# A two-layer graph kernel: normalisation and low parts moved from GpSimd to VectorE, h in fp16 parts

## The edit

Z of the first layer is computed on VectorE for all sixteen batches, z of the second for batches 0, 1, 14 and 15, and the low parts of the probabilities of batches 14 and 15. GpSimd negates the mean, so that z is an addition and a multiplication. The first layer's reciprocal standard deviation carries a factor of 4096, h is split into fp16 parts, the mask is read as the upper fp16 half of its fp32 1.0 (1.875), and the two weights of the first convolution are scaled once to undo both factors. The lists of all engines are ordered anew.

```diff
+Z1_ON_DVE = (0, 1, 2, 3, 4, 5, 6, 7, 8, 9, 10, 11, 12, 13, 14, 15,)
+Z2_ON_DVE = (0, 1, 14, 15,)
+LO_ON_DVE = (56, 57, 58, 59, 60, 61, 62, 63,)
...
-        h_hi = ring("h_hi", 2, [TILES, DIM], F32R)
-        h_lo = ring("h_lo", 2, [TILES, DIM], F32R)
+        h_hi = ring("h_hi", 2, [TILES, DIM], F16)
+        h_lo = ring("h_lo", 2, [TILES, DIM], F16)
...
             def rstd1_of(b):
                 pool.wait_ge(s_mv1, b + 1)
-                nc.gpsimd.tensor_scalar(var_eps1[b % 2][:], mean_var1[b % 2][:, :, 1], LN_EPS, None,
-                                        ALU.add).then_inc(s_vareps1, 1)
+                nc.gpsimd.tensor_scalar(neg_mean1[b % 2][:], mean_var1[b % 2][:, :, 0], -1.0, None, ALU.mult)
+                nc.gpsimd.tensor_scalar(var_eps1[b % 2][:], mean_var1[b % 2][:, :, 1], LN_EPS,
+                                        1.0 / (H_SCALE * H_SCALE), ALU.add, ALU.mult).then_inc(s_vareps1, 1)
...
             def rstd2_of(b):
 
                 pool.wait_ge(s_mv2, b + 1)
+                nc.gpsimd.tensor_scalar(neg_mean2[b % 2][:], mean_var2[b % 2][:, :, 0], -1.0, None, ALU.mult)
...
                 for t in range(TILES):
                     last = nc.gpsimd.tensor_scalar(z2[:, t, :], x2_kept[:, b, t, :],
-                                                   mean_var2[b % 2][:, t, 0:1], rstd2[b % 2][:, t:t + 1],
-                                                   ALU.subtract, ALU.mult)
+                                                   neg_mean2[b % 2][:, t:t + 1], rstd2[b % 2][:, t:t + 1],
+                                                   ALU.add, ALU.mult)
                 last.then_inc(s_z2, 1)
...
+            def scale_w():
+
+
+                dve.wait_ge(s_weights, WEIGHTS * 16)
+                nc.vector.tensor_scalar(w_root1_sb[:], w_root1_sb[:], 1.0 / H_SCALE, None, ALU.mult)
+                nc.vector.tensor_scalar(w_rel1_sb[:], w_rel1_sb[:], 1.0 / (1.875 * H_SCALE), None,
+                                        ALU.mult).then_inc(s_wscaled, 1)
...
+            def z1_of(b):
+                if b >= 2:
+                    dve.wait_ge(s_hlo, b - 1)
+                    dve.wait_ge(s_zT, b - 1)
+                dve.wait_ge(s_x[b % 4], arrivals(b, 4))
+                dve.wait_ge(s_rstd1, b + 1)
+                for t in range(TILES):
+                    last = nc.vector.tensor_scalar(z1[b % 2][:, t, :], x_in[b % 4][:, t, :],
+                                                   neg_mean1[b % 2][:, t:t + 1], rstd1[b % 2][:, t:t + 1],
+                                                   ALU.add, ALU.mult)
+                last.then_inc(s_z1_dve, 1)
...
+            def z2_of(b):
...
+            def prob_lo_of(b, t):
...
-                aggregate(gnn_a, (h_hi[b % 2], h_lo[b % 2]), mask[b % 4], s_agg1)
+                aggregate(gnn_a, (h_hi[b % 2], h_lo[b % 2]), mask[b % 4][:].bitcast(F16)[:, :, 1:2 * NODES:2], s_agg1)
```

More of the change, by code:

```diff
@@ L186, in tile_no, with done, z1_done, z2_done @@
             return b * TILES + t
+        def done(i, s_pool, s_dve, on_dve):
+            before = sum(k <= i for k in on_dve)
+            return (s_dve, before) if i in on_dve else (s_pool, i + 1 - before)
+        def z1_done(b):
+            return done(b, s_z1, s_z1_dve, Z1_ON_DVE)
+        def z2_done(b):
+            return done(b, s_z2, s_z2_dve, Z2_ON_DVE)
+        def prob_lo_done(n):
+            return done(n, s_problo, s_problo_dve, LO_ON_DVE)
         def wait_alone(eng, s_held, *waits):
@@ new lines, in _ @@
+            store(0); transpose_of(1, 2); transpose_of(1, 3); transpose_of(2, 0); transpose_of(2, 1)
+            load_adj(8, 0); load_adj(8, 1); load_adj(8, 2); load_adj(8, 3); load_x(8); transpose_of(2, 2)
+            transpose_of(2, 3); transpose_of(3, 0); transpose_of(3, 1); store(1); load_x(9); load_adj(9, 0)
+            load_adj(9, 1); load_adj(9, 2); load_adj(9, 3); transpose_of(3, 2); transpose_of(3, 3); store(2)
+            transpose_of(4, 0); transpose_of(4, 1); transpose_of(4, 2); load_x(10); load_adj(10, 0)
@@ new lines, in _ @@
+            load_adj(13, 1); load_adj(13, 2); store(5); load_adj(13, 3); load_x(13); transpose_of(7, 3)
+            transpose_of(8, 0); store(6); transpose_of(8, 1); load_x(14); store(7); transpose_of(8, 2)
+            transpose_of(8, 3); transpose_of(9, 0); transpose_of(9, 1); load_adj(14, 0); load_adj(14, 1)
+            load_adj(14, 2); load_x(15); transpose_of(9, 2); transpose_of(9, 3); load_adj(14, 3)
+            load_adj(15, 0); store(8); store(9); load_adj(15, 1); load_adj(15, 2); load_adj(15, 3)
@@ new lines, in _ @@
+            transpose_of(10, 0); transpose_of(10, 1); transpose_of(10, 2); transpose_of(10, 3)
+            transpose_of(11, 0); transpose_of(11, 1); transpose_of(11, 2); transpose_of(11, 3)
+            transpose_of(12, 0); store(10); transpose_of(12, 1); transpose_of(12, 2); transpose_of(12, 3)
+            transpose_of(13, 0); transpose_of(13, 1); store(11); transpose_of(13, 2); transpose_of(13, 3)
+            store(12); transpose_of(14, 0); transpose_of(14, 1); transpose_of(14, 2); transpose_of(14, 3)
@@ L268, in _ @@
+            store(13); transpose_of(15, 0); transpose_of(15, 1); transpose_of(15, 2); transpose_of(15, 3)
+            store(14); store(15)
             for i in range(2):
@@ L369, in batch @@
                 for t in range(TILES):
-                    last = nc.gpsimd.tensor_scalar(z2[:, t, :], x2_again[:, t, :], mean_var2[0][:, t, 0:1],
-                                                   rstd2[0][:, t:t + 1], ALU.subtract, ALU.mult)
+                    last = nc.gpsimd.tensor_scalar(z2[:, t, :], x2_again[:, t, :], neg_mean2[0][:, t:t + 1],
+                                                   rstd2[0][:, t:t + 1], ALU.add, ALU.mult)
                 last.then_inc(r_z, 1)
@@ new lines, in _ @@
+            h3T_hi_of(1); g3T_hi_of(1); unmask_of(4, 1); e2_of(2); exp_of(0, 3); h_hi_of(5); t4_of(1, 0)
+            hT_of(4); t4_of(1, 1); y1_hi_of(3); inv_deg_bc_of(4); t4_of(1, 2); t4_of(1, 3); exp_of(1, 0)
+            h3_hi_of(2); exp_of(1, 1); unmask_of(5, 0); h3T_hi_of(2); g3T_hi_of(2); e1T_of(4); unmask_of(5, 1)
+            e2_of(3); exp_of(1, 2); t4_of(2, 0); exp_of(1, 3); inv_deg_bc_of(5); t4_of(2, 1); y1_hi_of(4)
+            t4_of(2, 2); t4_of(2, 3); hT_of(5); unmask_of(6, 0); exp_of(2, 0); h3_hi_of(3); exp_of(2, 1)
@@ new lines, in _ @@
+            h_hi_of(6); g3T_hi_of(3); h3T_hi_of(3); e1T_of(5); unmask_of(6, 1); e2_of(4); exp_of(2, 2)
+            exp_of(2, 3); t4_of(3, 0); t4_of(3, 1); y1_hi_of(5); inv_deg_bc_of(6); h_hi_of(7); exp_of(3, 0)
+            t4_of(3, 2); hT_of(6); t4_of(3, 3); h3_hi_of(4); unmask_of(7, 0); exp_of(3, 1); h3T_hi_of(4)
+            g3T_hi_of(4); e1T_of(6); unmask_of(7, 1); e2_of(5); t4_of(4, 0); exp_of(3, 2); exp_of(3, 3)
+            t4_of(4, 1); t4_of(4, 2); inv_deg_bc_of(7); unmask_of(8, 0); hT_of(7); y1_hi_of(6); exp_of(4, 0)
@@ new lines, in _ @@
+            exp_of(4, 1); t4_of(4, 3); h3_hi_of(5); h_hi_of(8); unmask_of(8, 1); h3T_hi_of(5); g3T_hi_of(5)
+            exp_of(4, 2); e2_of(6); inv_deg_bc_of(8); e1T_of(7); t4_of(5, 0); exp_of(4, 3); exp_of(5, 0)
+            t4_of(5, 1); t4_of(5, 2); y1_hi_of(7); unmask_of(9, 0); hT_of(8); exp_of(5, 1); t4_of(5, 3)
+            h_hi_of(9); h3_hi_of(6); exp_of(5, 2); h3T_hi_of(6); g3T_hi_of(6); unmask_of(9, 1); e1T_of(8)
+            e2_of(7); inv_deg_bc_of(9); t4_of(6, 0); exp_of(5, 3); exp_of(6, 0); t4_of(6, 1); t4_of(6, 2)
@@ new lines, in _ @@
+            t4_of(8, 1); t4_of(8, 2); hT_of(11); y1_hi_of(10); exp_of(8, 0); h3_hi_of(9); exp_of(8, 1)
+            h_hi_of(12); t4_of(8, 3); g3T_hi_of(9); h3T_hi_of(9); e2_of(10); e1T_of(11); exp_of(8, 2)
+            t4_of(9, 0); exp_of(8, 3); inv_deg_bc_of(12); t4_of(9, 1); hT_of(12); t4_of(9, 2); y1_hi_of(11)
+            unmask_of(12, 0); t4_of(9, 3); exp_of(9, 0); exp_of(9, 1); h3_hi_of(10); unmask_of(12, 1)
+            h3T_hi_of(10); g3T_hi_of(10); e1T_of(12); h_hi_of(13); e2_of(11); exp_of(9, 2); exp_of(9, 3)
@@ L531, in _ @@
+            exp_of(13, 3); t4_of(14, 0); t4_of(14, 1); t4_of(14, 2); exp_of(14, 0); exp_of(14, 1); h3_hi_of(15)
+            t4_of(14, 3); unmask_of(15, 1); g3T_hi_of(15); h3T_hi_of(15); exp_of(14, 2); exp_of(14, 3)
+            t4_of(15, 0); t4_of(15, 1); t4_of(15, 2); exp_of(15, 0); exp_of(15, 1); t4_of(15, 3); exp_of(15, 2)
+            exp_of(15, 3)
             h3T, g_k = hT, [a1T, e1T, agg1T, agg2T]
@@ L693, in mean_var2_of @@
                 last.then_inc(s_mv2, 1)
+            def z2_of(b):
+                if b >= 1:
+                    dve.wait_ge(s_h3lo, b)
+                dve.wait_ge(s_x2, b + 1)
+                dve.wait_ge(s_rstd2, b + 1)
+                for t in range(TILES):
+                    last = nc.vector.tensor_scalar(z2[:, t, :], x2_kept[:, b, t, :],
+                                                   neg_mean2[b % 2][:, t:t + 1], rstd2[b % 2][:, t:t + 1],
+                                                   ALU.add, ALU.mult)
```

(88 more changed lines are left out.)

356 lines of the change are left out of this document (122 added, 234 removed).

## The program it belongs to

```python
def conv(x, w_rel, w_root, b):
    out = jnp.einsum('bnd,de->bne', x, w_root) + b
    for r in range(R):
        agg = jnp.einsum('bij,bid->bjd', masks[r], x) / deg[r]
        out = out + jnp.einsum('bjd,de->bje', agg, w_rel[r])
    return out
...
h = jnp.maximum(_layernorm(x, axis=-1), 0.0)
x = x + _L0_gnn_ref(h, ...)      # conv, elu, conv, elu; masks from adj == 1
h = jnp.maximum(_layernorm(x, axis=-1), 0.0)
x = x + _L1_gnn_ref(h, adj, ...) # e_k = leaky_relu((h * a_k) @ h.T), chosen by adj, softmax, @ h
```

## Baseline

| | |
|---|---|
| time, median of 3 runs | 338.54 us (337.28 to 340.24) |
| profiled execution, its own time | 334.0 us |
| its span | 331.9 us |
| mean granted TensorE clock | 0.956 |
| busy: TensorE | 284.4 us (86%) |
| busy: VectorE | 252.2 us (76%) |
| busy: GpSimd | 234.8 us (71%) |
| busy: ScalarE | 230.5 us (69%) |

### Profiler output for the unedited kernel

One profiled execution on the slowest core, in us unless ns is written; L12 is line 12 of the kernel. 1 busy time (PEld: TensorE's weight loads), 2 busy tenths in 40 slices (PEclk: granted clock), 3 DMA queues, 4 the chain that ended last, 5 costly groups with the idle time before them and its releaser, 6 DMA issues.

```text
span 331.9 us, 7420 instructions
## 1 busy us (share of the span) xinstructions
PE 284.4 (86%) x2234; PEld 221.4 (67%) x2234; DVE 252.2 (76%) x836; ACT 230.5 (69%) x403; POOL 234.8 (71%) x263
## 2 busy tenths in 40 slices
PE   8578979799989896997999799899889898966852
PEld 7356656777858685784787678668668676844542
DVE  3675886688989895787879798689698887785452
ACT  2655266797779785776977795888677896676640
POOL 3798439786978687796877659599969556766250
PEclk9799999799999997999999999999999999989676
DMA  7947102475737657369619283685483364264445
GB/s 225 309 138 247 32 16 51 111 177 129 159 64 165 156 138 139 74 165 281 116 32 237 54 204 93 129 219 116 80 193 63 64 113 80 67 125 91 82 96 116
DMA packets 95036, 42.71 MB, mean 129 GB/s; under 512 B 69906, under 2 KB 86804, under 8 KB 94996
## 3 DMA queue, kind: packets, MB, share of 16 engines
q1 hardware_dynamic: 93696, 41.96, 53.5%
q10 hardware_dynamic: 1300, 0.27, 0.4%
HBM read 21.24 MB, written 4.19 MB: 77 GB/s over the span
## 4 chain that ended last, share of the span: by engine, by line
PE 24%; POOL 22%; DMA 13%; issue 12%; ACT 8%; SPq 4%; DVE 3%; POOLq 0%; DVEq 0%; ACTq 0%
DMA probT<-prob_parts 12%; POOL z L305 6%; POOL z L325 6%; POOL prob_parts L336 5%; PE gnn_b L898 3%; ACT prob_parts L482 3%; POOL rstd L316 2%; PE score_ps L1002 2%; PE gnn_b L974 2%; PE gnn_b L976 2%; PE score_ps L1004 2%; PE score_ps L1008 2%; PE value_ps L1017 2%; SPq L227 2%; ACT prob L476 2%
## 5 line engine op out<-in xcount | busy, mean ns | idle before, releaser
L336 POOL TENSOR_TENSOR prob_parts<-prob,prob_parts 128x512 f16<-128x512 f32 x64 | 77.4, 1214 | 54.9 <-ACT prob_parts L482 54.0
L305 POOL TENSOR_SCALAR z<-x_in,mean_var,rstd 128x128 f32<-128x128 f32 x64 | 62.1, 983 | 1.2 <-POOL rstd L295 1.2
L325 POOL TENSOR_SCALAR z<-x_kept,mean_var,rstd 128x128 f32<-128x128 f32 x64 | 51.5, 817 | 2.8 <-POOL rstd L316 2.8
L482 ACT ACTIVATE prob_parts<-score,exp_bias 128x512 f16<-128x512 f32 x64 | 45.8, 715 | 9.0 <-DMA probT<-prob_parts 8.7
L1017 PE MATMUL value_ps<-h_hi,probT 128*128 128x130 f16 x256 | 38.0, 228 | 14.5 <-DMA probT<-prob_parts 12.5
L731 DVE CUSTOM_DVE_ANT_0 score<-score_ps,t 128x512 f32<-128x512 f32 x64 | 42.9, 681 | 8.0 <-ACT t L468 7.9
L476 ACT ACTIVATE prob<-score,exp_bias 128x512 f32<-128x512 f32 x64 | 46.0, 718 | 1.2 <-DVE exp_bias L741 0.9
L468 ACT ACTIVATE t<-score_ps 128x512 f32<-128x512 f32 x64 | 36.6, 595 | 13.7 <-PE score_ps L1008 10.4
L1002 PE MATMUL score_ps<-h3T_hi,g3T_hi 128*128 128x512 f32 x64 | 38.7, 605 | 7.2 <-DVE h3T_lo L709 7.2
L1017 PEld LDWEIGHTS value_ps<-h_hi,probT 128*128 128x128 f16 x256 | 25.0, 100 | 23.1 <-DMA probT<-prob_parts 14.3
L1019 PE MATMUL value_ps<-h_lo,probT 128*128 128x130 f16 x256 | 37.7, 226 | 0.0
(11 more groups left out here) (99 smaller groups left out, 736.0 us busy)
## 6 DMA issues: line engine op xcount, KB each, us to landing
adj_in<-in_adj SPq DMA_DIRECT2D x64, 256.0 KB, 3.6
x_in<-in_x SPq DMA_DIRECT2D x16, 256.0 KB, 3.3
out<-y_out SPq DMA_DIRECT2D x16, 256.0 KB, 3.0
probT<-prob_parts SPq DMA_TRANSPOSE x64, 3.1
w_root_sb<-in_L_gnn_w_root ACTq DMA_DIRECT2D x2, 64.0 KB, 3.6
w_rel_sb<-in_L_gnn_w_rel ACTq DMA_DIRECT2D x2, 64.0 KB, 4.1
a_cols<-in_L_gnn_a ACTq DMA_DIRECT2D x4, 0.5 KB, 5.9
b_rows<-in_L_gnn_b ACTq DMA_DIRECT2D x2, 0.5 KB
```

The source lines that it names most:

```text
L305: last = nc.gpsimd.tensor_scalar(z1[b % 2][:, t, :], x_in[b % 4][:, t, :], mean_var1[b % 2][:, t, 0:1], rstd1[b % 2][:, t:t + 1], ALU.subt ...
L325: last = nc.gpsimd.tensor_scalar(z2[:, t, :], x2_kept[:, b, t, :], mean_var2[b % 2][:, t, 0:1], rstd2[b % 2][:, t:t + 1], ALU.subtract, AL ...
L336: nc.gpsimd.tensor_tensor(prob_parts[t % 2][:, NODES:2 * NODES], prob[t % 2][:], prob_parts[t % 2][:, 0:NODES], ALU.subtract).then_inc(s_p ...
L482: nc.scalar.activation(prob_parts[t % 2][:, 0:NODES], score[n % 3][:], ACT.Exp, scale=-1.0, bias=exp_bias[b % 2][:, t:t + 1]).then_inc(s_p ...
```

## On the chip

The kernel now needs 2.9% less time.

| | before | changed |
|---|---|---|
| time, median | 337.91 us (336.01 to 340.24, 4 runs) | 328.29 us (327.87 to 335.9, 4 runs) |
| ratio | | 0.971, 95% interval 0.963 to 0.979 |
| profiled execution | 334.0 us, span 331.9 us | 328.19 us, span 326.2 us |

The kernel is faster by 2.9%. Executions of one kernel scatter by up to 12.7 us here, the longest of them at a low granted TensorE clock, and ratios leave such executions out. The profiled execution of before is shorter than the four that were timed, so the two traces differ by 5.7 us, and only these can be followed in them.

What follows compares the result with a forecast made beforehand. TensorE was taken to set the pace in the middle, with GpSimd's z as links of the chain. From 338.5 us, -10.3 (ends), +1 (negated means), +3 (queueing) and -4 (middle) gave 328.2; 8 in 10 between 317 and 338.

Steps and rivals of the forecast that it cites:

- the two z on GpSimd are links of the chain: Both normalisations on GpSimd: 6% each of the chain that ended last, delaying h, transposes and aggregation some 3 to 4 us.
- the z left on GpSimd would keep their price: Normalisation tiles on GpSimd: priced at 983 or 817 ns each, with no term for a cheaper form.
- the negations cost 1 us: Negated means: an allowance of +1 us in the sum.
- VectorE's z costs at most 279 ns a tile: Normalisation moved to VectorE: bounded by its statistics over the same 128x128 tile, 279 ns.
- the start gives 7.1 us: First batches: z of batch 0 from 3.9 to 1.1 us, second-layer z of batches 0 and 1 from 3.3 to 1.1 each.
- the 3 us allowed: Both ends of the kernel: +3 us for gains there that queueing on VectorE eats.
- the end gives 3.2 us: Last batches: z of batch 15 on VectorE gives 2.2 us, two low parts in line give 1.0.
- the middle gives 4 us of TensorE's idle time: Whole middle: only -4 us counted, as VectorE gets about 1.1 us more work per batch there.
- the slowdown to 345 us: VectorE's list: row minima delayed behind new z, 0.4 us a batch beyond all gains; slower by over 1% had 0.13.
- fp16 is worth nothing: Parts of h: fp16 keeps number and width of the products, so priced at nothing.
- 10.3 in the sum: Start and end together: gains of 2.8, 4.3, 2.2 and 1.0 us, before allowances and the middle.

## Looking back

### Why the prediction came out

The forecast was 328 us, the median fell from 337.91 to 328.29, but the sum that led to the forecast did not come about as it was put, and that the two numbers nearly agree is luck. The main cause of the gain is one that the sum had no term for: on GpSimd a tile of z costs 456 ns (median) as an addition of the negated mean and a multiplication, and 799 ns as a subtraction and a multiplication. With that form alone in the kernel before, the time fell by 5.5% (ratio 0.945, 0.931 to 0.959). With the subtraction put back into the changed kernel, for the twelve batches whose second-layer z stayed on GpSimd, the gain was gone (0.996, 0.990 to 1.003).

- *That the two z on GpSimd are links of the chain, so that cheaper ones pay although TensorE is near its load.* Right. With the addition form alone GpSimd's share of the chain that ended last went from 22 to 10% and TensorE's from 24 to 39%. This reading of the chain carried the direction.
- *That the z left on GpSimd would keep their price, and the negations cost 1 us.* This step failed. A negation costs 230 ns on GpSimd (median; 446 and 231 on average in the two layers), 10.8 us of GpSimd's busy time in all, and brings 340 ns for each of a batch's four tiles.
- *That VectorE's z costs at most 279 ns a tile, as its statistics do.* A little too low: 341 ns median, 380 mean. What mattered more was that, in the old lists, moving the first layer's z to VectorE is worth nothing beside the addition form: with the move the ratio was 0.948, without it 0.945. What the move is worth with the subtraction kept was not run.
- *That the start gives 7.1 us (2.8 from z of batch 0, 4.3 from z of the second layer of batches 0 and 1), of which queueing eats a part of the 3 us allowed.* This failed. TensorE transposes z of batch 0 at 8.67 us instead of 11.56, so the 2.8 us were won there; but x_kept of batch 0, the input of its second normalisation, starts at 35.4 us in both traces. In VectorE's list batch 0's mask (the adjacency matrix for the aggregation) stands behind the scaled weights, which wait for their transfer until 11.69 us. The mask starts at 11.97 us instead of 8.49, TensorE idles 4.0 us for it, and the first aggregation starts at 17.24 us instead of 15.13. Of the 4.3 us of the second layer, the low part of h that the scores wait for starts 0.5 us earlier in batch 0 (46.0 against 46.5 us) and 1.2 us earlier in batch 1 (61.1 against 62.3). When the mask was put ahead of the scaling, the aggregation started 2.9 us earlier than in the changed kernel, but TensorE's granted clock was 0.61 from 12 to 18 us and 0.50 from 18 to 24, and the span was 329.2 against 326.2 us. Whether the earlier start brought on that clock is not shown: with the order of the changed kernel up to there, a run with only the end's work put back on GpSimd had 0.52 and 0.50.
- *That the end gives 3.2 us.* Nearly: from the last x_kept to the end 37.1 us became 34.8, a gain of 2.3; with the end's z and low parts put back on GpSimd this stretch took 36.6 us.
- *That the middle gives 4 us of TensorE's idle time, and VectorE's extra work takes the rest.* The size is near: 3.4 us between the second normalisation's input of the first and of the last batch. The reason is not: the middle could give far more. With the addition form alone, in the old lists, that input of the last batch was there 12.2 us earlier than before (282.6 against 294.8 us). VectorE's load is not what took the rest: with the whole change in the old lists VectorE is busy the same 275 us, and the span was 320.2 us; so the slowdown to 345 us, by row minima delayed behind the new z, did not come either.
- *That fp16 is worth nothing.* Right: with the first layer's h in fp32r parts, and the rest as changed, the span is 326.4 against 326.2 us.
- *The order of the lists* had no term either. With the whole change in the old lists the span was 320.2 us and the median 322.4, so the new order gives back some 6 us, between batches 3 and 9 by the traces. The interval of that ratio (0.922 to 0.997) still overlaps with that of the change (0.963 to 0.979), so this is likely and not settled, and which steps of the lists lose it is open.

So two unpriced things, a larger gain by the cheaper form and a loss that goes with the new order, summed to about the same number. And of the 9.6 us between the medians 5.7 show in the traces, against 10.3 in the sum; for the rest the profiled execution of before was simply a short one (334.0 us).

### What to carry to other kernels

A diff that moves an instruction and also rewrites it has two prices: look for the same instruction with the rewrite but without the move before crediting the move. An engine at half load can still own the path; price its links by their length, not by its busy share. And a list ordered anew for a change is a change of its own: time the new instructions in the old order first.

### What the runs showed of the hardware

GpSimd computes (x + a) * b, with both operands one value per partition, on 128x128 fp32 in 447 to 456 ns, and (x - a) * b in 798 to 801 ns (medians of four traces, in both kernels' lists). Why the forms differ is not shown; the edit also takes the first operand from another tile, the negated means instead of the means, and the two were not separated. The Trainium skill, "GPSIMD Engine Reference", section "4.1 Engine selection", sends elementwise work to VectorE, with GpSimd at about twice the time for two inputs, while "1-input is roughly line-rate". The low parts, with two inputs, agree roughly (1185 against 692 ns). For z, with one tile as input, the ratio to VectorE's 341 ns is 1.3 in the addition form (456 ns), which is near; in the subtraction form GpSimd's 799 ns is more than twice that, so here the form decides more than the number of inputs. With the addition form in place, the move of the first layer's z to VectorE was not seen in the time of the old lists.

TensorE's clock at the start differs between runs whose lists there are the same: over the first 30 us 0.94 in the changed kernel and 0.72 with only the end's work put back on GpSimd, where the first x_kept starts 4.2 us later, ahead of the first changed step. In both TensorE had idled just before, 4.0 and 3.9 us for the first mask. The Trainium skill, "TensorE: Matmul & The Clock Gate", section "Part 1: The HAM clock gate", says that the clock follows how busy the array has recently been and that the cold stretch varies from run to run. The two traces agree with the variation; as the idle times are nearly the same, they do not test the first part. A lead of 3 us at the start can so be lost to the clock without any change of the kernel.
